# A four-layer graph network on one core: its first two layers run as one schedule instead of one after the other

## The edit

The second layer's work is cut into 64 units, each one chunk of one column block. Six column blocks are summed at once, in six accumulators, chunk by chunk of the table: a unit needs only the piece of the table that its chunk multiplies. Units 0 to 35 are multiplied beside blocks 2 to 7 of the first layer's stream, six in each block; the other 28 come behind the stream. The ring of eight slots becomes four slots for the stream and four for the raw chunks of the units, which are loaded from ScalarE's queue; eight places hold units between ScalarE and TensorE. The first layer has one accumulator instead of two. The square is written as u*(u - 2/mu), one VectorE instruction, with the constant in the bias of the last Exp. The prologue loads x in four pieces and the parameters from ScalarE's queue, and its tables and rank-one terms are spread over the first block of the stream. In the layer norms of layers one to three two of GpSimd's four small instructions go to VectorE.

```diff
-DADDS = 2 * NC - 1
...
-EARLY = 3
...
+DADDS = 2 * NC
+STREAMS = 4
+RAWS = 4
+PARTS = 8
+WIDE = 6
+AHEAD = 2
+UNITS = ([(c, i) for c in range(NC - 1) for i in range(WIDE)] + [(c, WIDE) for c in range(NC - 1)]
+         + [(NC - 1, i) for i in range(WIDE + 1)] + [(c, WIDE + 1) for c in range(NC)])
+NU = len(UNITS)
+LAST_OF = [max(k for k in range(NU) if UNITS[k][1] == i) for i in range(NB)]
+BESIDE = {0: 0, 1: 1, 3: 2, 4: 3, 6: 4, 7: 5}
...
+        def acc1(i):
+            return bank(i + 1) if i < WIDE else bank(i - WIDE)
+
+        def part_of(k):
+            return Q[:, CW * (k % PARTS):CW * (k % PARTS + 1)]
+
+        def raw_of(k):
+            return A[:, STREAMS + k % RAWS, :]
+
+        def squared_on_vector(k):
+            return k % 2 == 0 if k < 44 else k % 4 != 3
...
+            def stream_slot_free(n):
+                b, c = divmod(n, NC)
+                sp.wait_ge(used[0], n + 1)
+                sp.wait_ge(deg_add, b * DADDS + 2 * c + 1)
...
+            def stream_chunk(b, c):
+                n = b * NC + c
+                if c == 0:
+                    if b:
+                        pe.wait_ge(acc_copied[0], b)
+                    nc.tensor.matmul(bank(0), W0x, block_cols(Gb_flat, b), start=True, stop=False)
+                pe.wait_ge(stream_in[n % STREAMS], 16 * (n // STREAMS + 1))
+                if b == 0:
+                    pe.wait_ge(s_g, c + 1)
+                for k in range(CT):
+                    mm = nc.tensor.matmul(bank(0), Ga[:, CT * c + k, :], A[:, n % STREAMS, k * BW:(k + 1) * BW],
+                                          start=False, stop=c == NC - 1 and k == CT - 1)
+                mm.then_inc(used[0], 1)
+
+            def kernel_unit(k):
+                c, i = UNITS[k]
+                pe.wait_ge(s_exp, k + 1)
+                pe.wait_ge(g_ok[0], c + 1)
+                if c == 0 and i == WIDE:
+                    pe.wait_ge(acc_copied[0], NB)
+                if c == 0 and i == WIDE + 1:
+                    pe.wait_ge(acc_copied[1], 1)
+                for t in range(CT):
+                    mm = nc.tensor.matmul(acc1(i), Gb[:, CT * c + t, :], part_of(k)[:, t * BW:(t + 1) * BW],
+                                          start=c == 0 and t == 0, stop=c == NC - 1 and t == CT - 1)
+                mm.then_inc(used[1], 1)
...
+            for b in range(4):
+                logit_terms(b)
+            pe.wait_ge(par_in, 12 * 16)
+            turn_first(0)
+            turn_first(1)
+            first_table(0)
+            first_table(1)
+            for c in range(NC):
+                if c + AHEAD < NC:
+                    turn_first(c + AHEAD)
+                stream_chunk(0, c)
+                if c + AHEAD < NC:
+                    first_table(c + AHEAD)
+                if c >= 4:
+                    logit_terms(c)
+
+            for b in range(1, NB):
+                for c in range(NC):
+                    stream_chunk(b, c)
+                    if c == 7:
+                        next_table(0, b - 1, [(epi01, W1)])
+                    if b >= AHEAD and c in BESIDE:
+                        if b == AHEAD and c == 0:
+                            pe.wait_ge(f2_ok, NB)
+                        kernel_unit((b - AHEAD) * WIDE + BESIDE[c])
+                    if c == 0:
+                        degrees(b - 1)
+                    if c == 1:
+                        turn_result0(b - 1)
+                    if c == 5:
+                        turn_rows(0, b - 1)
+
+            first_unit = (NB - AHEAD) * WIDE
+            for k in range(first_unit, NU):
+                kernel_unit(k)
+                if k == first_unit:
+                    degrees(NB - 1)
+                if k == first_unit + 1:
+                    turn_result0(NB - 1)
+                if k == first_unit + 7:
+                    turn_rows(0, NB - 1)
+                if k == first_unit + 9:
+                    next_table(0, NB - 1, [(epi01, W1)])
+                if k - 2 in LAST_OF[0:WIDE]:
+                    turn_result1(LAST_OF.index(k - 2))
+                if k == LAST_OF[WIDE] + 4:
+                    turn_result1(WIDE)
...
+            def load_raw(k):
+                c, i = UNITS[k]
+                act.dma_start(raw_of(k).rearrange("p (t i) -> p t i", t=CT),
+                              adjT_v[:, CT * c:CT * (c + 1), i * BW:(i + 1) * BW]).then_inc(raw_in[k % RAWS], 16)
+
+            for k in range(RAWS):
+                load_raw(k)
...
+            def inverse(k):
+                act.wait_ge(s_mask, k + 1)
+                if k >= PARTS:
+                    act.wait_ge(used[1], k - PARTS + 1)
+                elif k == 4:
+                    act.wait_ge(f1_mm, NB)
+                    act.wait_ge(s_turned, NB)
+                nc.scalar.activation(part_of(k), raw_of(k), ACT.Ln, bias=tiny_c).then_inc(r_log, 1)
+                act.wait_ge(r_log, k + 1)
+                nc.scalar.activation(part_of(k), part_of(k), ACT.Exp, scale=-1.0).then_inc(r_inv, 1)
+                if k + RAWS < NU:
+                    load_raw(k + RAWS)
+                if not squared_on_vector(k):
+                    act.wait_ge(r_inv, k + 1)
+                    nc.scalar.activation(part_of(k), part_of(k), ACT.Square, bias=nimu_c).then_inc(u_act, 1)
+
+            def kernel(k):
+                if squared_on_vector(k):
+                    act.wait_ge(u_sq, vector_squares(k))
+                    nc.scalar.activation(part_of(k), part_of(k), ACT.Exp, scale=nk_c, bias=nki_c).then_inc(s_exp, 1)
+                else:
+                    act.wait_ge(u_act, scalar_squares(k))
+                    nc.scalar.activation(part_of(k), part_of(k), ACT.Exp, scale=nk_c).then_inc(s_exp, 1)
+
+            act.wait_ge(dconst, 8)
+            for k in range(NU):
+                for b in range(NB):
+                    first = AHEAD + 3 if b == 0 else WIDE * (b + 1) - 4
+                    if k == first:
+                        copy_result0(b)
+                    if k == max(first, WIDE * (b + 1) - 1):
+                        normal_rows(0, b, stage, [(h_turned[0], b)])
+                    if k == WIDE * (b + 1) + (2 if b == NB - 1 else 0):
+                        copy_turned(0, b)
+                if k - 12 in LAST_OF[0:3]:
+                    normal_rows(1, LAST_OF.index(k - 12), table_a)
+                inverse(k)
+                if k:
+                    kernel(k - 1)
+            kernel(NU - 1)
...
+            def logit_terms(b):
+                dve.wait_ge(f2_mm, b + 1)
+                nc.vector.tensor_scalar(block_cols(f2_bc, b), bank(6), bf2_c, None, ALU.add).then_inc(f2_ok, 1)
+                dve.wait_ge(f1_mm, b + 1)
+                if b:
+                    dve.wait_ge(f1_sum, b)
+                nc.vector.tensor_tensor(yT_k, bank(7).rearrange("p (k d) -> p k d", d=P),
+                                        ident[:, :].unsqueeze(1).broadcast_to([P, BT, P]), ALU.mult).then_inc(f1_pick, 1)
+                dve.wait_ge(f1_pick, b + 1)
+                nc.vector.tensor_reduce(f1_col[:, b * BT:(b + 1) * BT], yT_k, AX.X, ALU.add).then_inc(f1_sum, 1)
...
+            def mask(k):
+                c, i = UNITS[k]
+                r = raw_of(k)
+                dve.wait_ge(raw_in[k % RAWS], 16 * (k // RAWS + 1))
+                if c == i:
+                    for t in range(CT):
+                        d = r[:, t * (BW + P):t * (BW + P) + P]
+                        op = nc.vector.scalar_tensor_tensor(d, ident[:, :], 0.0, d, ALU.is_equal, ALU.mult)
+                    op.then_inc(s_diag, 1)
+                    dve.wait_ge(s_diag, sum(u[0] == u[1] for u in UNITS[:k + 1]))
+                nc.vector.scalar_tensor_tensor(r, r, 0.5, r, ALU.is_lt, ALU.mult).then_inc(s_mask, 1)
+
+            def square(k):
+                if squared_on_vector(k):
+                    dve.wait_ge(r_inv, k + 1)
+                    nc.vector.scalar_tensor_tensor(part_of(k), part_of(k), imu2_c, part_of(k),
+                                                   ALU.subtract, ALU.mult).then_inc(u_sq, 1)
+
+            def unit(k):
+                if k + 2 < NU:
+                    mask(k + 2)
+                square(k)
...
+            for b in range(1, NB):
+                for c in range(NC):
+                    degree_adds(b * NC + c)
+                    if c == 0:
+                        degree_out(b - 1)
+                    if c == 1:
+                        add_rows(0, b - 1)
+                        row_stats(0, b - 1)
+                    if b == 1 and c < 5:
+                        unit(3 + c)
+                    if b >= AHEAD and c in BESIDE:
+                        unit((b - AHEAD) * WIDE + BESIDE[c] + PARTS)
                 table1(b - 1)
...
+            first_unit = (NB - AHEAD) * WIDE
+            for k in range(first_unit, LAST_OF[WIDE - 1] + 3):
+                if k + PARTS < NU:
+                    unit(k + PARTS)
+                if k == first_unit:
+                    degree_out(NB - 1)
```

(191 more changed lines are left out.)

410 lines of the change are left out of this document (137 added, 273 removed).

## The program it belongs to

```python
h = relu(layernorm(x))
x = x + relu(concat([h, adj @ h]) @ W0.T + b0)   # first layer
h = relu(layernorm(x))
mask = (adj < 0.5) & ~eye                                    # second layer
r = where(mask, adj, 1.0)
S = where(mask, exp(-(1/r - 1/mu)**2 / (2*sigma**2)), 0.0)
x = x + S @ (h @ W1 + B)
# third layer: masked softmax attention over adj; fourth: two degree-scaled
# products with adj and a nearest-neighbour search between them
```

## Where the time went without the edit

| | |
|---|---|
| time, median of 3 runs (range) | 2039.67 us (2036.82 to 2046.19) |
| profiled execution: its time / span of its trace | 2038.56 us / 2036.9 us |
| granted TensorE clock, mean | 0.936 |
| TensorE matmul busy | 1711.5 us (84%) |
| VectorE busy | 1354.1 us (66%) |
| ScalarE busy | 984.5 us (48%) |
| GpSimd busy | 435.0 us (21%) |
| memory read, mean rate | 352.92 MB, 176 GB/s |

### Profiler output for the unedited kernel

One profiled execution on the slowest core, in us unless ns is written; L12 is line 12 of the kernel. 1 busy time (PEld: TensorE's weight loads), 2 busy tenths in 40 slices (PEclk: granted clock), 3 DMA queues, 4 the chain that ended last, 5 costly groups with the idle time before them and its releaser, 6 DMA issues.

```text
span 2036.9 us, 17822 instructions
## 1 busy us (share of the span) xinstructions
PE 1711.5 (84%) x5800; PEld 960.1 (47%) x5800; DVE 1354.1 (66%) x1196; ACT 984.5 (48%) x703; POOL 435.0 (21%) x285
## 2 busy tenths in 40 slices
PE   2999999666666666797777799999989999989998
PEld 1644444222222235686666686444434434434443
DVE  2556676688888769999999980222139999953322
ACT  1221312599999977789777772000024444410000
POOL 1011111211111213331233320300000110127770
PEclk9999999878888887998888999999989999989999
DMA  3987778344554413443333444988830000049994
GB/s 103 325 304 252 245 237 264 136 165 167 181 182 170 165 48 123 160 171 129 129 130 133 162 168 152 315 273 283 276 116 0 0 10 10 0 147 353 360 367 154
DMA packets 155243, 359.79 MB, mean 177 GB/s; under 512 B 8368, under 2 KB 13360, under 8 KB 151104
## 3 DMA queue, kind: packets, MB, share of 16 engines
q1 hardware_dynamic: 145104, 342.38, 49.1%
q0 software_dynamic: 5872, 14.75, 2.2%
q10 hardware_dynamic: 4224, 2.10, 0.3%
HBM read 352.92 MB, written 6.29 MB: 176 GB/s over the span
## 4 chain that ended last, share of the span: by engine, by line
PE 42%; DVE 19%; ACT 14%; issue 13%; POOL 10%; DVEq 1%; SPq 1%; DMA 0%; ACTq 0%; POOLq 0%
PE ps L385 31%; DVE work L1099 7%; ACT adj_ring L717 4%; POOL small L1175 3%; PE ps L469 3%; POOL small L1173 3%; ACT work L677 2%; DVE work_small L920 2%; DVE work L1101 2%; POOL small L1179 2%; DVE adj_ring L978 2%; POOL small L1177 2%; ACT work L713 2%; ACT work L665 1%; PE ps L477 1%
## 5 line engine op out<-in xcount | busy, mean ns | idle before, releaser
L385 PE MATMUL ps<-adj_ring,table_a 128*128 128x512 f32 x1024 | 452.5, 598 | 8.6 <-ACT table_a L806 6.7
L385 PE MATMUL ps<-work,table_b 128*128 128x512 f32 x512 | 261.2, 669 | 117.4 <-ACT work L677 117.4
L385 PEld LDWEIGHTS ps<-adj_ring,table_a 128*128 128x128 f32 x1024 | 193.8, 192 | 241.0 <-issue 238.3
L555 PE MATMUL ps<-work 128*128 128x512 f32 x512 | 266.6, 603 | 10.7 <-ACT work L793 4.8
L477 PE MATMUL ps<-work,table_a 128*128 128x256 f32 x1024 | 228.9, 382 | 13.0 <-ACT table_a L617 13.0
L1173 POOL TENSOR_SCALAR small<-small 128x4 f32<-128x4 f32 x24 | 58.3, 2429 | 825.7 <-DVE small L902 825.7
L385 PEld LDWEIGHTS ps<-work,table_b 128*128 128x128 f32 x512 | 107.4, 216 | 264.0 <-issue 180.5
L385 PE MATMUL ps<-adj_ring,table_b 128*128 128x512 f32 x512 | 223.5, 593 | 1.6 <-POOL work L1201 1.6
L477 PEld LDWEIGHTS ps<-work,table_a 128*128 128x128 f32 x1024 | 194.0, 192 | 38.8 <-ACT table_a L617 13.2
L469 PE MATMUL ps<-ident,adj_ring 128*128 128x128 f32 x1024 | 145.4, 303 | 73.1 <-ACT adj_ring L717 46.8
L793 ACT ACTIVATE work<-ps 128x2048 f32<-128x2048 f32 x64 | 119.6, 1877 | 158.4 <-DVE work L1101 111.1
(11 more groups left out here) (152 smaller groups left out, 2059.7 us busy)
## 6 DMA issues: line engine op xcount, KB each, us to landing
adj_ring<-in_adjT SPq DMA_DIRECT2D x250, 1024.0 KB, 5.7
adj_ring<-in_adj SPq DMA_DIRECT2D x32, 2048.0 KB, 7.7
work<-in_adjT SPq DMA_DIRECT2D x3, 2048.0 KB, 14.2
work<-in_inlT SPq DMA_DIRECT2D x8, 512.0 KB, 4.5
table_plain<-h_stage POOLq DMA_DIRECT2D x8, 256.0 KB, 4.1
table_a<-table_plain POOLq DMA_DIRECT2D x1, 2048.0 KB, 13.2
table_scaled<-table_a POOLq DMA_DIRECT2D x4, 512.0 KB, 3.9
work<-table_scaled,work POOLq DMA_INDIRECT x128, 5.3
```

The costliest lines, as they stand in the source:

```text
L385: mm = nc.tensor.matmul(acc(b), G[:, CT * c + k, :], src(c, k), start=(c == 0 and k == 0 and L != 0), stop=(c == NC - 1 and k == CT - 1))
L555: nc.tensor.matmul(bank(j), z_st[u], zT[:, j * BW:(j + 1) * BW], start=True, stop=False)
```

## Forecast, written ahead of the run

TensorE bounds the first layer, ScalarE the second; overlapped, 55 + 80 + 330 + 41 + 136 puts the third layer's first penalty at 642 us, 92 earlier, plus 8 from GpSimd's chain: 1940 us, range 1898 to 1990.

## Measured

The edit saved 3.5% of the run time.

The changed kernel takes 1970.68 us (median of 4 runs, 1969.0 to 1972.69) against 2042.85 us before (median of 4 runs, one more than on the page before): ratio 0.965, 95% interval 0.9622 to 0.9679, faster by 72 us. It was forecast 100 us faster, at 1940 us, and the time lies inside the range of 1898 to 1990 us; but of the terms of the sum only the start of the stream and blocks 2 to 7 came out near their sizes; the other three did not, and their misses partly cancelled.

What follows compares the result with a forecast made beforehand.

Steps and rivals of the forecast that it cites:

- the start of the stream: First layer's stream: begins at 55 us instead of 83.83, since tables and rank-one terms leave the prologue.
- blocks 2 to 7: First layer's stream: 34.2 us plus six units of 3.44 each, 55 a block, 330 in all, plus 41 of waits.
- the other three: Blocks 0 and 1 at 80 us, stream end to first penalty at 136, and some 8 us gained in the third layer.
- the overlap: First and second layers: ScalarE's kernels run under the stream's products; third layer's first penalty at 642 us, 92 earlier.
- a wait of 8.3 us at five block ends: First layer: TensorE waits for four ScalarE passes of 1.877 us and the single accumulator's copy; 41 us in all.
- The step that failed first: Blocks 0 and 1 of the first layer's stream: 80 us together, with VectorE also getting masks and logit terms.
- The second: Stream's end to third layer's first penalty: ScalarE's 20 units of three passes, five squares and epilogues, 136 us.
- The third: From the third layer's first penalty on: shorter GpSimd chain at the layer's start gives some 8 us; rest left alone.
- The way to slower: Small rings make engines wait at every unit, clock 0.86, blocks 72 us, block-end waits double: 2083 us; slower given 0.05.

## Review

### Why the forecast was right in direction and short in its terms

**The main cause is the overlap, as forecast.** Before, the first layer kept TensorE busy (95.24 of 100 us) while ScalarE idled, and the second layer the other way round (ScalarE 99.68 of 100). Multiplying 36 of the second layer's 64 units beside the first layer's stream lays ScalarE's passes under TensorE's products. With these products put behind the stream, and the units, rings, prologue and norms kept, the kernel took 2036.51 us instead of 1970.68: the overlap is worth 66 us, out of 72 us that the whole change gained. What the rest brings nearly cancels: GpSimd's shorter chain gains 29 us, and the rest of the change without the overlap costs 24 us, by the traces (first penalty, which begins the third layer, at 758.1 us against 733.7 before). The 66 us are what is left after the waits at block ends that come with the overlap: with the first layer's results copied one unit earlier the overlap keeps its place, the waits go, and the kernel took 1912.73 us, 124 less than with the products behind the stream (8 of them from shorter waits ahead of block 2, by the traces).

**The blocks with units, forecast 371 us, took 367.3.** A block was put at 55 us, with a wait of 8.3 us at five block ends, because the only accumulator is free again after a copy that stands on ScalarE behind another unit. The trace shows 8.69 us at each of the five, and 54.0 us a block without them. The wait comes from the place of the copy, and one accumulator is enough: with the copy one unit earlier in ScalarE's order, while TensorE multiplies its last unit into another bank, the kernel took 58 us less than the changed one. The Trainium skill says, on the page "Perfetto Trace Analysis" (section "Matmuls"), that independent groups of products should rotate through the banks of PSUM, so that emptying one overlaps the next group's products. The trace agrees, with 8.69 us idle at each of these block ends, where nothing stood ahead of the next block's first product, and with the copy earlier, while a group of another layer is multiplied, TensorE doesn't wait for it at the ends of blocks 2 to 6. Whether a second accumulator would do as well wasn't tried.

**The step that failed first: blocks 0 and 1, forecast 80 us, took 109.9.** The forecast gave the two blocks some 12 us more than before, for VectorE's masks and logit terms, and counted the wait for the copy only at five later block ends, though the same copy stands at the ends of blocks 0 and 1. TensorE's waits between the start of the stream and block 2 (us in total, times, longest):

```profile
PE ps L387 <- ACT y_turned L711: 21.1, 2, 16.8
PE ps L392 <- DMA adj_ring<-in_adjT: 5.3, 2, 2.7
```

That is 26 of the 30 us: 16.8 us at the end of block 0, where ScalarE went on with its units and VectorE with the last logit term before the copy, 4.3 us at the end of block 1, and 5.3 us for two chunks of block 1 that landed late. Their slots came back late from VectorE's degree sums, for which SyncE's queue waited 56.4 us in block 1, against 0.4 us for TensorE; whether eight slots instead of four would have hidden that wasn't tried. With the copy one unit earlier the 16.8 us became 11.1 and the 4.3 became 0.8. The prologue's work isn't gone either: it stands between the chunks, and TensorE was busy 48.80 of the 65.60 us up to block 1 and 83.56 of the 109.9 in all. VectorE, by whose work the forecast had sized the two blocks, was busy 73.95 us of them.

**The second: behind the stream, forecast 136 us, it took 163.** The forecast took this stretch as ScalarE's work for 20 units and the epilogues. That work was sized nearly right (142.14 us busy, with 21 units), but the sum took ScalarE as busy throughout, and it was idle for 20 us. TensorE waited 57 us there for VectorE's table piece, row sums and result copies, VectorE came to them only behind units that stood eight ahead on ScalarE, and ScalarE waited 13.4 us for the norms of these results and 6.9 us for places that TensorE hadn't given back; so the last units came 13.25 us apart. With VectorE's copies four units earlier TensorE's waits for them fell to 28 us, the last units came 7.36 us apart, and the kernel took 1954.24 us, 16.4 less.

**The third, to the other side: what stands behind the third layer's first penalty, forecast 8 us shorter, was 29 us shorter.** The forecast gave the shorter GpSimd chain only its place at the start of the layer. It stands in each of the layer's eight blocks: in the kernel before, ScalarE's rows waited for it six times, 53.8 us in all, and TensorE behind them 28.9 us; in the changed kernel ScalarE waited 4.4 us. One pass of it in the kernel before, on VectorE and GpSimd (start us, us, engine, line, what):

```profile
839.81 4.45 DVE L1023 SCALAR_TENSOR_TENSOR adj_ring<-f_bc,small,adj_ring 128x4096 f32<-128x4096 f32 x1
840.09 4.26 POOL L1173 TENSOR_SCALAR small<-small 128x4 f32<-128x4 f32 x1 [54.06 <-DVE small L902]
844.30 4.42 DVE L1026 CUSTOM_DVE_ANT_0 adj_ring<-adj_ring,work 128x4096 f32<-128x4096 f32 x1
844.43 5.18 POOL L1175 TENSOR_TENSOR small<-small,columns 128x4 f32<-128x4 f32 x1
...
848.84 4.42 DVE L1031 SCALAR_TENSOR_TENSOR adj_ring<-adj_ring 128x4096 f32<-128x4096 f32 x1
849.70 3.61 POOL L1177 TENSOR_TENSOR small<-small 128x4 f32<-128x4 f32 x1
...
853.24 4.48 DVE L1023 SCALAR_TENSOR_TENSOR adj_ring<-f_bc,small,adj_ring 128x4096 f32<-128x4096 f32 x1
853.50 4.31 POOL L1179 TENSOR_SCALAR small<-small 128x4 f32<-128x4 f32 x1 [0.20 <-POOL small L1177]
```

Four values a partition take GpSimd 3.6 to 5.2 us, 17.7 us for the four instructions, and each of them ends within 1 us of the end of a long VectorE instruction. In the layer's last block, where VectorE had nothing to do beside them, the four took 2.1 us. With the four put back in this layer alone the kernel took 1999.75 us, 29 more, and from the first to the last of the layer's 32 logits it was 471.2 us again instead of 445.6 (469.4 before). So the misses of 30 and 27 us to one side and 21 us to the other partly cancelled, and the forecast of 100 us met 72. That the time fell inside the forecast's range was luck in part: without the 21 us that it left out, the kernel would have taken some 1992 us, by an estimate from these traces, and the range ended at 1990.

**The way to slower didn't come up.** The forecast's strongest way to a slower kernel was small rings that make the engines wait at every unit, with the granted clock down to 0.86. In blocks 2 to 6 the granted clock was 0.93, and TensorE waited only at the block ends.

### What to carry to other kernels

When two stages with different limits are laid over each other, go through each engine's queue in order and ask, at every point where a buffer comes back, which other work stands ahead of the instruction that frees it: here one line on ScalarE was worth 58 us, nearly as much as the 66 us of the overlap. An engine's work between two stages is its time only if nothing that it waits for stands behind its own later results; here rings with a fixed lead of eight units turned a late copy into a round trip of 13.25 us for each of the last units. Small instructions that stand in a chain in every block are to be counted once for each block, and at the time they take beside the other engines' work (17.7 us here for four that took 2.1 us alone).

### What the runs showed of the hardware

A GpSimd instruction on 128x4 values (the power in the norm) took 1.0 us when VectorE's long instruction started after it and 5.2 us when it had started before. The same instruction twice in the changed kernel, each with VectorE's logits:

```profile
713.11 1.01 POOL L1259 TENSOR_TENSOR row_scales<-row_scales,columns 128x4 f32<-128x4 f32 x1 [21.51 <-DVE row_scales L973]
713.54 4.47 DVE L1098 SCALAR_TENSOR_TENSOR adj_ring<-f_bc,small,adj_ring 128x4096 f32<-128x4096 f32 x1
...
729.52 4.49 DVE L1098 SCALAR_TENSOR_TENSOR adj_ring<-f_bc,small,adj_ring 128x4096 f32<-128x4096 f32 x1
729.69 5.19 POOL L1259 TENSOR_TENSOR row_scales<-row_scales,columns 128x4 f32<-128x4 f32 x1 [11.61 <-DVE row_scales L973]
```

The Trainium skill says, on the page "SBUF — State Buffer" (section "Who interferes with whom"), that a VectorE instruction with two inputs in SBUF contends with a GpSimd instruction that reads SBUF. The trace agrees: 5.19 us against 1.01. VectorE's instruction isn't longer where GpSimd came first, 4.47 us against a median of 4.48.

The four instructions of the norm in the kernel before, in the third layer's last block, where no long VectorE instruction runs (start us, us, engine, line, what):

```profile
1256.71 0.22 POOL L1173 TENSOR_SCALAR small<-small 128x4 f32<-128x4 f32 x1 [17.36 <-DVE small L902]
1257.01 1.04 POOL L1175 TENSOR_TENSOR small<-small,columns 128x4 f32<-128x4 f32 x1
1258.13 0.20 POOL L1177 TENSOR_TENSOR small<-small 128x4 f32<-128x4 f32 x1
1258.53 0.24 POOL L1179 TENSOR_SCALAR small<-small 128x4 f32<-128x4 f32 x1 [0.20 <-POOL small L1177]
```

So the same four take 2.1 us alone and 17.7 us beside VectorE's instructions of 4.4 us.

After the 8.69 us without a product at the end of block 3, the two records of the next block's first product take 2.07 us at a granted clock of 0.50 (288.49 to 290.56 us), which is the lower of TensorE's two levels, 1.2 GHz. Where TensorE goes straight on, in the run with the copy earlier, they take 1.02 us at a granted clock of 1.00 (262 to 264 us), 2.4 GHz. So a wait costs more than it lasts: with the waits gone, the same 690 records of blocks 2 to 6 kept TensorE busy for 260.63 us instead of 269.90, at a mean granted clock of 0.99 instead of 0.93.
